# Attention's finish, moved by group of heads into the blocks of later groups

## The chip, the cores and the metric

The kernel runs on one core of a Trainium2 chip. It is one program of 63205 instructions, launched once. The metric is the device time of one execution in microseconds (us); lower is better. The engines are TensorE (PE in the profile, its weight loads PEld), VectorE (DVE), ScalarE (ACT), GpSimd (POOL) and SyncE (SP), which issues most DMAs. Each runs its own instructions in order and waits on semaphores for the others.

## What is computed

Four transformer layers in a row over x of 4 batches, 1024 tokens and 256 channels. Each layer is a normalisation and then the sum of the input, a mixing part and a feed-forward part:

```python
xn = _layernorm(x, axis=-1)
x = x + attention_i(xn) + ffn_i(xn)          # i = 0, 1, 2, 3
```

Layers 0, 1 and 3 mix by causal attention; layer 2 mixes by a recurrence and isn't touched here. The core of the three, per head:

```python
p = softmax(mask(q @ k.T * scale))
out = p @ v
```

Layer 0 has 16 heads of 16 channels and no output projection: its `out` is added to x as it is. Layer 3 has 16 heads and `out @ w_out.T + b_out`. Layer 1 is differential attention, with 8 pairs of maps over values of 32 channels:

```python
y = softmax(q1 @ k1.T) @ v - lam * softmax(q2 @ k2.T) @ v
y = (y @ wo.T) * 0.8
```

## The kernel before

`attention` (L770) is one stage of the program. It runs twelve times: four batches each of layer 0 (L2794), layer 1 (L2833) and layer 3 (L2957). A stage is a block of instructions for each engine, fully unrolled, and ends in a barrier of all engines (L67), so that nothing of the next stage begins before the last instruction of this one. An earlier stage has made q, k and v of the batch and the other terms of the sum.

The heads are cut into groups that fill one PSUM bank with their transposed output: 4 groups of 4 maps in layers 0 and 3, 8 groups of 2 maps in layer 1. The queries are cut into two halves (c = 0 and c = 1) of 512, the keys into tiles (kt) of 128. A unit (L779) is one half of the queries, one group and one tile of keys; the first half has 4 tiles of keys for each group, all on the diagonal, the second half 8, of which the last 4 are. The order is half, group, tile. Two score pairs are a block of the loop (L909, L1009): a unit is a block in layers 0 and 3, half a block in layer 1, and so all three have 48 blocks, 16 in the first half and 32 in the second.

In block b TensorE makes the scores of block b (L846, into banks 4 to 7, two at a time) and multiplies the values of block b - 2 (L863) into bank 0 or 1, which a group's tiles accumulate into; layers 0 and 3 have the second score pair behind the values, layer 1 ahead of them. ScalarE takes the exponentials (L937), which frees the score banks. VectorE masks the tiles on the diagonal (L1020), and when a group's last tile is done it copies the group's sums, 128 x 512, out of bank 0 or 1 into `a.o` (`keep_sums`, L1002). The last row of each map's sums is the denominator, because the values carry a column of ones.

The finish turns these transposed sums into output rows:

- `turn` (L868): for one tile of 128 queries and four groups, four transposes into one bank (L881).
- `give` (L958): reciprocals of the denominators (L971, or L984 with the factor lambda at L985) and the multiplication into `a.y` (L972, or L986 to L988 for the two maps and their difference). In layer 0 also the addition to `m.acc` (L976).
- `turn_back` (L885) and `keep_back` (L952), layers 1 and 3: the tile's 256 channels are transposed back (L890) and copied (L956).
- `project` (L894) and `add` (L945): two products with the output weights (L897) and the addition to `m.acc` (L949).

All of it needs every group of the half. The finish of the first half is therefore spread over blocks of the second half from block 19 on, a piece to a block (`finishing`, L790): 4 pieces in layer 0, 12 in layer 3, 16 in layer 1. The finish of the second half is done in a row behind the last block (`in_a_row`, L791 and L1039); this stretch, from the last copy of sums to the last addition, is called the tail here. `a.o` holds all groups of a half and some more (6 or 11 places), `a.y` two tiles.

Two other jobs share the blocks. The next batch's normalisation (`NextNormalisation`, L312) runs on VectorE from block 0 (statistics, blocks 0 to 7; fourteen short steps of an inverse root, blocks 9 and 10; `vector_apply`, L374, two tiles a block, blocks 11 to 14), with four times four transposes by TensorE (`tensor_turn`, L383, blocks 12 to 15, banks 2 and 3 in turn) and their copies (`vector_keep`, L389, blocks 13 to 16). In layer 0 `combine` (L1004) adds the routed experts' rows to `m.acc` in blocks 15 to 22. `store_sums` (L113) issues the two stores of `m.acc` from SP, each when its four tiles are added.

Of the kernel before, what the change touches and what calls it, by code (L numbers as in the profile page):

```python
# [19 lines left out]
P = 128  # L20
# [28 lines left out]
NEXT_ROOT, NEXT_TURN = 10, 12  # L49
# [63 lines left out]
def store_sums(sp, m, dst, batch, added):  # L113


    for t in range(0, NT, TC):
        sp.wait_ge(added, t + TC)
        sp.dma_start(tiles_of(dst)[:, bass.ds(batch * NT + t, TC), :], m.acc[:, t:t + TC, :]).then_inc(m.stored[t // TC], 16)
# [193 lines left out]
class NextNormalisation:  # L312
# [457 lines left out]
def attention(nc, m, a, maps, width, wout, out_scale, batch, store=None, routed=None):  # L770
# [9 lines left out]
    n_units = len(units)  # L780
    last_of = [max(n for n, u in enumerate(units) if u[:2] == (c, g)) for c in range(NC) for g in range(groups)]
    halves = groups * P // CH
# [5 lines left out]
    spaced = [(step, j, half) for j in range(TC) for step, half in  # L788
              [("turn", half) for half in range(halves)] + ([("back", 0), ("project", 0)] if wout is not None else [])]
    finishing = {groups * TC // per_block + lag + 1 + i: place for i, place in enumerate(spaced)}  # L790
# [18 lines left out]
    with stage(nc, "scored", "exped", "masked", "summed", "evac", "turned", "steps", "given", "y_turned", "y_stored",  # L809
# [19 lines left out]
        def _(sp):  # L829
            if store is not None:  # L830
                sp.sem_clear(m.acc_in)
                ahead.sync_end(sp)
                store_sums(sp, m, store, batch, added)

        @block.tensor
        def _(pe):
# [31 lines left out]
            def turn(t, half):  # L868
                c, j = divmod(t, TC)
                u = halves * t + half  # L870
                if j == 0:
                    pe.wait_ge(evac, groups * (c + 1))
                    if c == 0 and half == 0 and ahead is not None:
                        pe.wait_ge(ahead.kept, NT // 2)
                if c == 0 and u >= 1:
                    pe.wait_ge(given, u)
                if c == 1 and u >= halves * TC + 4:
                    pe.wait_ge(given, u - 3)
                for i in range(TC):
                    group = c * groups + half * TC + i  # L880
                    last = pe.transpose(m.ps[:, turn_bank(u), i * P:(i + 1) * P],  # L881
                                        a.o[:, group % places, j * P:(j + 1) * P], m.ident[:, :])
                last.then_inc(turned, 1)

            def turn_back(t):  # L885
                pe.wait_ge(given, halves * (t + 1))
                if t >= 1:
                    pe.wait_ge(added, t if t < TC else t - 1)
                for k in range(KD):
                    last = pe.transpose(m.ps[:, project_bank(t), k * P:(k + 1) * P], a.y[:, t % 2, k * P:(k + 1) * P],  # L890
# [10 lines left out]
            def finish(piece, t, half):  # L901
                if piece == "turn":
                    turn(t, half)
# [5 lines left out]
            for block in range(n_blocks + lag):  # L909
# [9 lines left out]
                if ahead is not None and 0 <= block - NEXT_TURN < NT // 2:  # L919
                    ahead.tensor_turn(pe, block - NEXT_TURN, 2 + (block - NEXT_TURN) % 2)  # L920
                if block in finishing:
                    finish(*finishing[block])
            pe.wait_ge(exped, n_units * pairs)
            for piece, j in in_a_row:
                for half in range(halves if piece == "turn" else 1):
                    finish(piece, TC + j, half)
# [14 lines left out]
        def _(dve):  # L941
# [16 lines left out]
            def give(t, half):  # L958
                u = halves * t + half
                if half == 0 and wout is not None and t >= 2:  # L960
                    dve.wait_ge(y_turned, t - 1)
                if u >= 1:
                    dve.wait_ge(given, u)
                sums = m.ps[:, turn_bank(u), :].rearrange("p (h c) -> p h c", c=width)
                heads = CH // width
                r = m.small[:, half * heads:(half + 1) * heads]
                y = a.y[:, t % 2, half * D // halves:(half + 1) * D // halves]
                dve.wait_ge(turned, u + 1)
                if maps == 4:
                    y3 = y.rearrange("p (h c) -> p h c", c=HD)  # L970
                    step(dve.reciprocal(r, sums[:, :, HD]))  # L971
                    dve.tensor_tensor(y3, sums[:, :, 0:HD], r.unsqueeze(2).broadcast_to([P, NM, HD]),  # L972
                                      ALU.mult).then_inc(given, 1)
                    if wout is None:
                        dve.wait_ge(given, u + 1)
                        dve.tensor_tensor(m.acc[:, t, :], m.acc[:, t, :], y, ALU.add).then_inc(added, 1)  # L976
                else:
                    vd = 2 * HD
                    pair = sums.rearrange("p (h s) c -> p h s c", s=2)
                    r2 = r.rearrange("p (h s) -> p h s", s=2)  # L980
                    y3 = y.rearrange("p (h c) -> p h c", c=vd)
                    z3 = a.z[:, half, :].rearrange("p (h c) -> p h c", c=vd)
# [2084 lines left out]
```

## Time and profile before

| | us |
|---|---|
| median of 3 runs | 4310.5 (4308.81 to 4316.56) |
| profiled execution, its span | 4408.9 |
| TensorE busy in it | 3614.8 (82%) |
| VectorE busy | 2660.9 (60%) |
| ScalarE busy | 1796.8 (41%) |
| GpSimd busy | 812.8 (18%) |
| mean granted share of TensorE's clock | 0.910 |

The profiled execution is one of its own, beside the timed runs, and the only time known of it is its span from the first instruction to the last. Its times are microseconds from the span's start. Busy times of matmuls overlap, as they are pipelined. In rows of the timeline the brackets at the end say how long the engine had been idle and what released it; rows of instructions that follow closely are merged (x4) under the first one's start. The granted clock is the share of full speed that TensorE had: 1.00 is 2.4 GHz, 0.50 is 1.2 GHz.

### The profile page before, as it was taken

To read this page: it belongs to the slowest core of one execution; us is meant where nothing else is said; L and a number is where in the kernel's file an instruction comes from. 1 tells how busy PE (TensorE), PEld (TensorE's weight loads), DVE (VectorE), ACT (ScalarE), POOL (GpSimd) and SP (SyncE) were. 2 spreads that over 40 slices of the span, in tenths; PEclk is the share of its full clock that TensorE was granted. 3 is DMA by queue.
4 is the path that set the end of the run, shared out by engine and by line. 5 is a ranking of instruction groups with operands and counts; after the bars stand their busy time and mean duration, and the time that the engine had idled before them with its cause. 6 is when DMAs were issued, how large, how long until landed. Compare 5 with 4: busy or idle time off the path is not lost. (4 is left out here: it accounts for less than half of the span.)

```text
span 4408.9 us, 63205 instructions
## 1 busy us (share of the span) xinstructions
PE 3614.8 (82%) x23244; PEld 2169.4 (49%) x23244; DVE 2660.9 (60%) x5896; ACT 1796.8 (41%) x2806; POOL 812.8 (18%) x1018
## 2 busy tenths in 40 slices
PE   5876787778768888888894988887988988898897
PEld 3423334335166373554732656655653653663672
DVE  5756666657567474664756555454765665664764
ACT  2262361452645546354453444343035126216216
POOL 3012111120122020110201233232311210220220
PEclk8987897888889999999996999998999999999999
DMA  5411403214140000000002000002000000000000
GB/s 190 122 43 63 130 30 112 86 62 131 30 154 1 6 25 6 25 1 29 1 6 79 5 24 29 10 20 79 1 1 30 1 1 30 1 1 30 1 1 11
DMA packets 147091, 177.14 MB, mean 40 GB/s; under 512 B 16384, under 2 KB 123392, under 8 KB 146688
## 3 DMA queue, kind: packets, MB, share of 16 engines
q1 hardware_dynamic: 139008, 153.81, 11.1%
q0 software_dynamic: 6144, 16.79, 1.2%
q8 instruction: 187, 3.06, 0.3%
q10 hardware_dynamic: 1632, 2.49, 0.2%
q14 instruction: 120, 0.98, 0.1%
HBM read 126.40 MB, written 51.38 MB: 40 GB/s over the span
## 5 line engine op out<-in xcount | busy, mean ns | idle before, releaser
L741 DVE TENSOR_REDUCE arena<-ps 128x2 f32<-128x1024 f32 (+3 forms) x768 | 698.5, 951 | 160.9 <-PE ps L709 89.7
L937 ACT ACTIVATE arena<-ps 128x1024 f32<-128x1024 f32 (+3 forms) x768 | 575.6, 812 | 229.5 <-PE ps L846 177.9
L1020 DVE TENSOR_TENSOR arena<-arena,tri 128x256 f32<-128x256 f32 x512 | 208.5, 421 | 320.2 <-ACT arena L937 293.7
L846 PE MATMUL ps<-arena 64*128 64x512 f16 (+3 forms) x1536 | 258.1, 351 | 137.0 <-ACT arena L937 76.9
L937 ACT ACTIVATE attention<-ps 128x1024 f32<-128x1024 f32 (+3 forms) x384 | 287.9, 809 | 185.1 <-PE ps L846 185.1
L863 PE MATMUL ps<-arena 128*17 128x512 f32 (+3 forms) x3072 | 349.9, 530 | 11.3 <-DVE arena L1020 9.0
L2600 ACT ACTIVATE arena<-ps 128x256 f32<-128x256 f32 x192 | 63.6, 381 | 622.1 <-PE ps L2542 575.6
L846 PEld LDWEIGHTS ps<-arena 64*128 64x128 f16 x1536 | 70.9, 94 | 492.8 <-ACT arena L937 369.1
L863 PE MATMUL ps<-attention,live 128*33 128x512 f32 (+3 forms) x1536 | 290.1, 501 | 0.0
L709 PE MATMUL ps<-arena 64*128 64x512 f16 (+3 forms) x1536 | 237.8, 336 | 48.0 <-DVE arena L741 26.9
L1190 PE MATMUL ps<-gated_parts,weight_parts 128*128 128x256 f32 x1536 | 214.1, 294 | 46.0 <-DVE operands L1287 46.0
L493 PE MATMUL ps<-arena,xn_t 128*128 128x512 f32 (+1 forms) x512 | 205.4, 552 | 41.3 <-PEq L67 27.0
L1190 PEld LDWEIGHTS ps<-gated_parts,weight_parts 128*128 128x128 f32 x1536 | 196.4, 194 | 55.1 <-DVE operands L1287 53.7
L2675 POOL TENSOR_TENSOR arena<-arena 128x256 f32<-128x256 f32 x192 | 122.3, 637 | 536.5 <-DVE arena L2626 536.5
L2003 PE MATMUL ps<-ffn_parts,weights 128*128 128x512 f32 x512 | 157.3, 460 | 70.3 <-POOL ffn_parts L2345 38.4
L2530 PE MATMUL ps<-xn_t,arena 128*128 128x256 f32 x768 | 207.5, 393 | 1.8 <-DVE arena L2626 1.8
L705 PE MATMUL ps<-mask_col,mask_row 64*128 64x64 bf16 x2048 | 116.9, 195 | 63.1 <-DVE arena L741 51.6
L493 PEld LDWEIGHTS ps<-arena,xn_t 128*128 128x128 f32 x512 | 104.5, 214 | 124.1 <-issue 104.9
L2003 PEld LDWEIGHTS ps<-ffn_parts,weights 128*128 128x128 f32 x512 | 107.3, 213 | 109.5 <-POOL ffn_parts L2345 39.3
L1020 DVE TENSOR_TENSOR attention<-attention,tri 128x256 f32<-128x256 f32 x256 | 101.9, 421 | 95.0 <-ACT attention L937 94.1
L705 PEld LDWEIGHTS ps<-mask_col,mask_row 64*128 64x128 bf16 x2048 | 66.0, 95 | 185.3 <-DVE arena L741 92.8
L2530 PEld LDWEIGHTS ps<-xn_t,arena 128*128 128x128 f32 x768 | 137.6, 189 | 37.3 <-issue 15.7
(333 smaller groups left out, 6938.0 us busy)
## 6 DMA issues: line engine op xcount, KB each, us to landing
arena<-w_experts SPq DMA_DIRECT2D x128, 256.0 KB
acc<-sums SPq DMA_DIRECT2D x16, 1024.0 KB, 5.9
x_next<-sums SPq DMA_DIRECT2D x16, 1024.0 KB, 8.4
arena<-slots_x SPq DMA_DIRECT2D x32, 512.0 KB, 4.6
slots_y<-arena SPq DMA_DIRECT2D x32, 512.0 KB, 4.4
sums<-acc SPq DMA_DIRECT2D x24, 512.0 KB, 2.9
making<-basis SPq DMA_DIRECT2D x16, 768.0 KB, 6.4
slots_x<-arena SPq DMA_DIRECT2D x1, 4096.0 KB, 29.2
```

Of the source, the lines that this page charges most:

```text
L493: last = pe.matmul(m.ps[:, 2 * (t % 2) + j, 0:w], m.xn_t[:, k, t * P:(t + 1) * P], wqkv[:, k, c0:c0 + w], start=(k == 0), stop=(k == KD - 1))
L705: pe.matmul(out[:, odd, w - P + H * i:w - P + H * i + H], m.mask_row[half, i, :], m.mask_col[half, i, half], start=(i == 0), stop=False, s ...
L709: last = pe.matmul(out[:, odd, 0:w], a.q[half, pair, qt * P:(qt + 1) * P], a.k[half, pair, c * CH:c * CH + w], start=not diag, stop=True, ...
L741: dve.reduce_max(a.mp[:, 2 * j:2 * j + 2, qt, c], out[:, :, 0:w], AX.X).then_inc(self.pair_out, 1)
L846: last = pe.matmul(m.ps[:, 4 + 2 * (v % 2) + odd, q0:CH], a.k[half, pair, kt * P:(kt + 1) * P], a.q[half, pair, c * CH + q0:(c + 1) * CH], ...
L863: last = pe.matmul(m.ps[width * hh:width * hh + w, unit % 2, q0:CH], a.v[:, kt, vh, :], a.p[:, (pairs * n + hh // 2) % ring, hh % 2, q0:CH ...
L937: act.activation(a.p[:, v % ring, :, q0:CH], m.ps[:, b:b + 2, q0:CH], ACT.Exp, scale=HD ** -0.5).then_inc(exped, 1)
L1020: dve.tensor_tensor(diag, diag, keep, ALU.min).then_inc(masked, 1)
L1190: last = pe.matmul(m.ps[:, 4 + n % 2, j * QT:(j + 1) * QT], w[wp][:, k, i * P:(i + 1) * P], f.x[:, xp, k, columns(q)], start=(k, (wp, xp)) ...
L2003: last = pe.matmul(m.ps[:, pair("up", n) + j, :], wt[:, k, i * P:(i + 1) * P], f.x[:, q, k, chunk(c)], start=(k, q) == terms[0], stop=(k, ...
L2530: pe.matmul(part(n, j), wt[:, k, i * P:(i + 1) * P], m.xn_t[:, k, columns(q)], start=(j == 0 and k == 0), stop=False, skip_group_check=True)
L2675: pool.tensor_tensor(f.h[:, r, n % 3, :], f.h[:, r, n % 3, :], f.wb[:, r, columns(q)], ALU.mult).then_inc(weighted, 1)
```

## The change

The finish goes by group of heads instead of by tile of queries.

- `turn(u)` takes one group u of one half and transposes its four query tiles into bank 2. It stands at the end of the block behind the one in which the group's sums were copied (`turned_at`), for every group but the very last; that one is turned behind the last block. In layers 0 and 3 these are blocks 6, 10, 14, 18, 26, 34 and 42; in layer 1 blocks 4, 6, 8, ... 18 and then 22, 26, ... 46.
- `give(u)` divides that group's sums for all four tiles at once, into `a.y`, which now holds all eight tiles. In layer 0 it adds them to `m.acc`, 64 channels of four tiles. It runs on VectorE in the same block as the turn.
- Back and project go by tile as before. Those of the first half stand in blocks 19 to 26 (8 pieces), those of the second half in the tail, where project pieces of a tile follow the back of the next one and each tile has a bank of its own (4 to 7).
- `a.o` has two places. `keep_sums` waits for the turn of the group two before.
- The next normalisation's turns stand in blocks 12, 14, 16 and 18, in bank 3 alone, each waiting for the copy of the one before.
- In layer 0 `combine` waits for the gives issued ahead of it, and the stores count eight group additions instead of eight tiles.

```diff
-NEXT_ROOT, NEXT_TURN = 10, 12
+NEXT_ROOT, NEXT_APPLY, NEXT_TURNS = 10, 11, (12, 14, 16, 18)
...
+        self.buffers = 1 if root_by_vector else 2
...
-        if i >= 2:
-            pe.wait_ge(self.kept, i - 1)
+        if i >= self.buffers:
+            pe.wait_ge(self.kept, i - self.buffers + 1)
...
-    in_a_row = [(step, k - d) for k in range(TC + 2) for step, d in (("project", 2), ("turn", 0), ("back", 1))
-                if 0 <= k - d < TC and (wout is not None or step == "turn")]
+    turned_at = [last // per_block + lag + 1 for last in last_of]
+    group_at = {block: u for u, block in enumerate(turned_at) if block < n_blocks + lag}
+    begin = turned_at[groups - 1] + 1
+    spaced = [(step, j) for j in range(TC) for step in ("back", "project")] if wout is not None else []
+    finishing = {begin + i: place for i, place in enumerate(spaced)}
+    in_a_row = [(step, k - d) for k in range(TC + 1) for step, d in (("back", 0), ("project", 1))
+                if 0 <= k - d < TC and wout is not None]
...
     def turn_bank(u):
-        return 2 if u < halves * TC else 4 + u % 4
+        return 2
     def project_bank(t):
-        return 3 if t < TC else 2 + t % 2
+        return 3 if t < TC else 4 + t % TC
...
+            def turn(u):
+                pe.wait_ge(evac, u + 1)
+                if u >= 1:
                     pe.wait_ge(given, u)
+                for j in range(TC):
+                    last = pe.transpose(m.ps[:, turn_bank(u), j * P:(j + 1) * P], a.o[:, u % places, j * P:(j + 1) * P],
+                                        m.ident[:, :])
                 last.then_inc(turned, 1)
...
-                if ahead is not None and 0 <= block - NEXT_TURN < NT // 2:
-                    ahead.tensor_turn(pe, block - NEXT_TURN, 2 + (block - NEXT_TURN) % 2)
+                if ahead is not None and block in NEXT_TURNS:
+                    ahead.tensor_turn(pe, NEXT_TURNS.index(block), 3)
+                if block in group_at:
+                    turn(group_at[block])
                 if block in finishing:
                     finish(*finishing[block])
+            turn(n_groups - 1)
             pe.wait_ge(exped, n_units * pairs)
             for piece, j in in_a_row:
...
+            def give(u):
+                c, g = divmod(u, groups)
+                sums = m.ps[:, turn_bank(u), :]
+                r = m.small[:, (u % 2) * NM:(u % 2) * NM + TC * maps]
+                dve.wait_ge(turned, u + 1)
                 if u >= 1:
                     dve.wait_ge(given, u)
+                y = a.y[:, c, :, g * D // groups:(g + 1) * D // groups]
...
                 if unit >= places:
-                    dve.wait_ge(turned, halves * TC)
+                    dve.wait_ge(turned, unit - places + 1)
...
+                    given_before = sum(at < block for at in turned_at)
+                    dve.wait_ge(added, given_before)
                     combine(block - COMBINED)
...
-                    if 0 <= block - NEXT_TURN - 1 < NT // 2:
-                        ahead.vector_keep(dve, block - NEXT_TURN - 1, 2 + (block - NEXT_TURN - 1) % 2)
+                    if block - 1 in NEXT_TURNS:
+                        ahead.vector_keep(dve, NEXT_TURNS.index(block - 1), 3)
...
+                if block in group_at:
+                    give(group_at[block])
                 if block in finishing:
                     finish(*finishing[block])
+            give(n_groups - 1)
...
-    a.o = ar.take(groups + groups // 4 + 1, CH)
-    a.y = ar.take(2, D)
+    a.o = ar.take(2, CH)
+    a.y = ar.take(NC, TC, D)
```

## Rows read from the trace of the kernel before

**Rows 1.** The page's first part: the span of the profiled execution.

```profile
span 4408.9 us, 63205 instructions
```

**Rows 2.** Windows: length, busy time of each engine, granted clock; first half of layers 1, 3.

```profile
1411.80:1442.30 30.50, 28.03 (x194) 9.93 (x192) 25.07 (x80) 20.68 (x32) 0.00 (x0) 0.89 0.00 1
...
1418.00:1431.00 13.00, 13.00 (x102) 4.69 (x100) 10.60 (x39) 10.39 (x16) 0.00 (x0) 0.99 0.01 2
1431.00:1444.00 13.00, 11.83 (x88) 4.64 (x86) 12.45 (x35) 7.74 (x12) 0.00 (x0) 1.00 0.00 1
...
3278.00:3289.00 11.00, 8.60 (x92) 2.17 (x84) 9.39 (x39) 9.70 (x16) 0.00 (x0) 1.00 0.01 1
```

**Rows 3.** Groups of instructions by line, VectorE, 1418 to 1431 us.

```profile
L1002 DVE COPY attention<-ps 128x512 f32<-128x512 f32 x4 | 2.7, 676 | 0.0
```

**Rows 4.** Timeline (start, duration, engine, line): a turn among layer 1's blocks.

```profile
1461.76 0.65 PE L881 MATMUL ps<-ident,attention 128*128 128x128 f32 x4
...
1462.35 0.61 PE L846 MATMUL ps<-live 64*128 64x512 f16 x4
```

**Rows 5.** Timeline, VectorE: copies of a group's sums, layer 1's second half.

```profile
1466.53 0.69 DVE L1002 COPY attention<-ps 128x512 f32<-128x512 f32 x1
...
1477.58 0.69 DVE L1002 COPY attention<-ps 128x512 f32<-128x512 f32 x1
...
1507.37 0.69 DVE L1002 COPY attention<-ps 128x512 f32<-128x512 f32 x1 [4.04 <-PE ps L863]
...
1516.18 0.69 DVE L1002 COPY attention<-ps 128x512 f32<-128x512 f32 x1 [4.04 <-PE ps L863]
```

**Rows 6.** Timeline: the tail of layer 1, first batch.

```profile
1523.63 0.69 DVE L1002 COPY attention<-ps 128x512 f32<-128x512 f32 x1 [2.67 <-PE ps L863]
...
1525.23 0.21 DVE L984 RECIPROCAL small<-ps 128x8 f32<-128x8 f32 x1 [0.91 <-PE ps L881]
...
1526.26 0.29 DVE L988 TENSOR_TENSOR attention<-attention 128x128 f32<-128x128 f32 x1
...
1531.07 2.07 PE L897 MATMUL ps<-arena,attention 128*128 128x256 f32 x4 [2.66 <-DVE attention L956]
...
1546.82 0.42 DVE L949 SCALAR_TENSOR_TENSOR acc<-ps,acc 128x256 f32<-128x256 f32 x1 [2.17 <-PE ps L897]
```

**Rows 7.** Timeline: the tail of layer 3, last batch.

```profile
4392.80 0.69 DVE L1002 COPY arena<-ps 128x512 f32<-128x512 f32 x1 [0.62 <-PE ps L863]
...
4394.40 0.26 DVE L971 RECIPROCAL small<-ps 128x16 f32<-128x16 f32 x1 [0.91 <-PE ps L881]
...
4395.18 0.44 PE L890 MATMUL ps<-ident,arena 128*128 128x128 f32 x2 [0.47 <-DVE arena L972]
...
4396.31 1.13 PE L897 MATMUL ps<-arena 128*128 128x256 f32 x4 [0.70 <-DVE arena L956]
...
4397.27 0.60 PE L881 MATMUL ps<-ident,arena 128*128 128x128 f32 x4
...
4405.06 0.42 DVE L949 SCALAR_TENSOR_TENSOR acc<-ps,acc 128x256 f32<-128x256 f32 x1 [1.22 <-PE ps L897]
```

**Rows 8.** Timeline: the tail of layer 0, first batch.

```profile
311.09 0.69 DVE L1002 COPY arena<-ps 128x512 f32<-128x512 f32 x1 [0.62 <-PE ps L863]
...
313.40 0.42 DVE L976 TENSOR_TENSOR acc<-acc,arena 128x256 f32<-128x256 f32 x1
...
316.66 0.42 DVE L976 TENSOR_TENSOR acc<-acc,arena 128x256 f32<-128x256 f32 x1
```

**Rows 9.** One line's waits, L383: releaser, us in all, times.

```profile
  DVE xn L374: 87.4, 53
```

**Rows 10.** Windows: tail of layer 1, the stage behind it, tail of layer 3.

```profile
1524.40:1547.30 22.90, 13.28 (x56) 10.10 (x56) 12.76 (x48) 0.00 (x0) 0.00 (x0) 0.79 0.00 1
...
1549.40:1555.00 5.60, 5.52 (x10) 3.12 (x11) 1.29 (x2) 2.43 (x3) 2.14 (x4) 0.51 0.63 193
...
4393.50:4405.50 12.00, 7.55 (x40) 5.49 (x40) 5.74 (x16) 0.00 (x0) 0.00 (x0) 1.00 0.01 2
```

More of the change, by code:

```diff
@@ L780, in attention @@
     n_units = len(units)
+    n_groups = NC * groups
     last_of = [max(n for n, u in enumerate(units) if u[:2] == (c, g)) for c in range(NC) for g in range(groups)]
-    halves = groups * P // CH
     per_block = 2 // pairs
@@ L832, in _ @@
                 ahead.sync_end(sp)
-                store_sums(sp, m, store, batch, added)
+                store_sums(sp, m, store, batch, added, NT if wout is not None else n_groups)
         @block.tensor
@@ L866, in values @@
                 last.then_inc(summed, 1)
[L868 to L875, printed above, removed]
-                    pe.wait_ge(given, u)
[L877 to L882, printed above, removed]
+            def turn(u):
+                pe.wait_ge(evac, u + 1)
+                if u >= 1:
+                    pe.wait_ge(given, u)
+                for j in range(TC):
+                    last = pe.transpose(m.ps[:, turn_bank(u), j * P:(j + 1) * P], a.o[:, u % places, j * P:(j + 1) * P],
+                                        m.ident[:, :])
                 last.then_inc(turned, 1)
             def turn_back(t):
-                pe.wait_ge(given, halves * (t + 1))
-                if t >= 1:
-                    pe.wait_ge(added, t if t < TC else t - 1)
+                pe.wait_ge(given, groups * (t // TC + 1))
+                if t == 0 and ahead is not None:
+                    pe.wait_ge(ahead.kept, NT // 2)
+                if 1 <= t < TC:
+                    pe.wait_ge(added, t)
                 for k in range(KD):
-                    last = pe.transpose(m.ps[:, project_bank(t), k * P:(k + 1) * P], a.y[:, t % 2, k * P:(k + 1) * P],
+                    last = pe.transpose(m.ps[:, project_bank(t), k * P:(k + 1) * P], a.y[:, t // TC, t % TC, k * P:(k + 1) * P],
                                         m.ident[:, :])
@@ L899, in project, with finish @@
                 last.then_inc(projected, 1)
-            def finish(piece, t, half):
-                if piece == "turn":
-                    turn(t, half)
+            def finish(piece, t):
                 if piece == "back":
@@ L918, in _ @@
                     score(2 * block + 1)
[L919 to L920 removed]
+                if ahead is not None and block in NEXT_TURNS:
+                    ahead.tensor_turn(pe, NEXT_TURNS.index(block), 3)
+                if block in group_at:
+                    turn(group_at[block])
                 if block in finishing:
                     finish(*finishing[block])
+            turn(n_groups - 1)
             pe.wait_ge(exped, n_units * pairs)
             for piece, j in in_a_row:
[L925 to L926 removed]
+                finish(piece, TC + j)
         @block.scalar
@@ L1036, in _ @@
                         keep_sums(last_of.index(n))
+                if block in group_at:
+                    give(group_at[block])
                 if block in finishing:
                     finish(*finishing[block])
+            give(n_groups - 1)
             for piece, j in in_a_row:
-                for half in range(halves if piece == "turn" else 1):
-                    finish(piece, TC + j, half)
+                finish(piece, TC + j)
 def attention_live(ar, heads, vd):
@@ L1061, in attention_memory @@
     a = Memory()
-    a.o = ar.take(groups + groups // 4 + 1, CH)
-    a.y = ar.take(2, D)
+    a.o = ar.take(2, CH)
+    a.y = ar.take(NC, TC, D)
     a.yt = ar.take(2, D)
```

56 lines of the change are left out of this document (23 added, 33 removed).

## The prediction

> **What bounds the kernel now.** I read the page first, then the timeline of one attention stage of each kind (layer 1, layer 3, layer 0), then windows over its parts, and last who waited for whom. The profiled execution spans 4408.9 us [rows 1], 98 us above the median of 4310.5 us of the three timed runs. I work out microseconds gained and lost in the profile and take the same number off the median; the attention stages repeat within a few hundredths from batch to batch, so nothing is scaled.
>
> The attention function runs twelve times: four batches each of layer 0 (no output projection), layer 1 (pairs of maps, so twice as many groups) and layer 3. Each stage has three parts with different limits.
>
> In the first half of the queries (blocks 0 to 15) every block is on the diagonal and carries masks, and VectorE also prepares the next normalisation. In layer 1, between 1418 and 1431 us TensorE is busy for all of 13.00 us and VectorE for 10.60; four groups pass, seen by the four copies of L1002 [rows 2, 3]. In the 13 us behind it VectorE is at 12.45 and TensorE is waiting at times [rows 2]. Layer 3 has VectorE at 9.39 of 11 us and ScalarE at 9.70 [rows 2]. So nothing is much idle there, and VectorE least towards the end of the half. That is where the change puts work.
>
> In the second half (blocks 16 to 47) the transposes stand on TensorE's path in layer 1: a turn of four began at 1461.76 and the next score at 1462.35, 0.59 us later [rows 4]. While the old finish ran, a group took 11.05 us from copy to copy (1466.53 to 1477.58); with nothing added it took 8.81 (1507.37 to 1516.18) [rows 5]. The difference of 2.24 us is two turns (1.18) and one back and project (1.06): TensorE pays all of it.
>
> The third part is the tail behind the last copy. Nothing overlaps it, as the next stage starts behind a barrier. It lasts from 1524.32 to 1547.24 in layer 1 (22.9 us) [rows 6], from 4393.49 to 4405.48 in layer 3 (12.0 us) [rows 7] and from 311.78 to 317.08 in layer 0 (5.3 us) [rows 8]. VectorE and TensorE take turns in it, each waiting for the other.
>
> **What the tails give.** The change leaves one turn and one give there, and in layers 1 and 3 the four backs, projects and adds. In layer 1 the first give of the old tail starts at 1525.23 and ends at 1526.55, 2.23 us after the copy's end [rows 6]. Behind a give I use layer 3's first tile: back at 4395.18, project 1.13 us later at 4396.31, TensorE free for the next instruction 0.96 us after that, the project itself done after 1.13 [rows 7]. The four projects no longer wait for a give between them, since all four tiles of y are ready; a back of two transposes, half of 0.59 or 0.3 us, goes between [rows 4]. So from the first back to the last add: 1.13 + 2 x (0.96 + 0.3) + 0.96 + 1.13 + 0.05 + 0.42 = 6.2 us. VectorE's copy and add, about 0.4 us each per tile, fit beside that. Layer 1: 2.23 + 0.05 + 6.2 = 8.5 us, 14.4 less. Layer 3: its give starts at 4394.40 and the back follows 1.69 us after the copy's end [rows 7], so 7.9 us, 4.1 less. Layer 0: the first add begins at 313.40 and ends at 313.82, the last begins at 316.66 [rows 8]; three sets of 1.09 go, 3.3 us. Four batches: 4 x (14.4 + 4.1 + 3.3) = 87 us.
>
> **What the blocks pay.** The number and size of the instructions stay: as many transposes, reciprocals and multiplies of as many elements, in another order. The question is only what lies beside them.
>
> Layer 1, first half: six groups are turned in blocks 4 to 14. A give occupies VectorE for 1.32 us (1525.23 to 1526.55) [rows 6]. In blocks 4, 6 and 8 VectorE has (13.0 - 10.6) / 4 = 0.6 us free per group and TensorE none [rows 2, 3]; the bounds are TensorE's 0.59 and the whole give of 1.32. I take 0.85, near 1.32 - 0.6 with something for the misfit: 2.6 us. In blocks 10, 12 and 14 VectorE is full and pays 1.32 each, 4.0 us, but two of the next normalisation's copies of transposed tiles leave for the second half (the turns move to blocks 12, 14, 16, 18); they are of the size of the L1002 copy, 0.68 us in this window, about 0.6 of it exposed [rows 3]: minus 1.2. Sum 5.4 us.
>
> Layer 1, second half: nine turns (blocks 16 to 46) where eight were, plus two of the normalisation's turns that come from the first half: 3 x 0.59 = 1.8 us [rows 4]. Backs and projects are as many as before. Layer 1 pays 7.2 us of its 14.4 and gains 7.2 a batch, 29 us.
>
> Layer 3: a give holds VectorE for 0.78 us (4394.40 to 4395.18) [rows 7]. Block 6 pays 0.65, as all three engines are near full [rows 2], between nothing and 0.78; block 10 pays 0.78; block 14 pays 0.78 less the two copies that leave, minus 0.4. Second half: again four turns, four backs, four projects, plus two normalisation turns of 0.59, part of it in the short gaps that TensorE has while ScalarE is the limit: 0.5 (nothing to 1.2). Sum 1.5, gain 2.6 a batch, 10 us.
>
> Layer 0: the give has an add of its own, 1.09 us [rows 8], and so blocks 6 and 10 pay 0.9 and 1.1, block 14 nothing, the second half 0.5. Sum 2.5, gain 0.8 a batch, 3 us.
>
> Queues: the first store on SP waits for the first half's sums, which come earlier in every layer; the last store still follows the tail. GpSimd's queue isn't touched. The new wait in the combine of layer 0 is for gives that are ahead of it on the same engine, and costs nothing but the last one's write. The buffer for sums shrinks to two; the copy then waits for the turn of the group two before, which is at least two blocks old.
>
> Together 29 + 10 + 3 = 42 us, so 4310.5 - 42 = about 4268 us; the profile would go to about 4367.
>
> **A wait that TensorE gets.** Each turn in a block now waits for its own group's copy, one block old, and the next block's scores stand behind it in TensorE's queue; ScalarE waits for these, and VectorE's masks for ScalarE. Such a wait exists already: the normalisation's transposes (L383) waited 53 times for VectorE, 87.4 us, 1.65 us each [rows 9]. I expect the new one to be short, as TensorE passes a block of scores and values between the copy and the turn, and the time in which VectorE is late is already in the sum.
>
> **TensorE's clock.** Layer 1's old tail was granted 0.79 on average, partly the lower level of 1.2 GHz: four matmuls of a project took 2.07 us there against 1.13 in layer 3's tail, which was granted 1.00 with TensorE busy 7.55 of 12.00 us [rows 6, 7, 10]. The stage behind layer 1's tail began at 0.51 [rows 10]. The new tail is denser than layer 3's old one, so I expect the full level. The Trainium skill, "TensorE: Matmul & The Clock Gate", Part 1, says that the throttled state is the default and that activity releases it. By that rule the denser tail should hold the clock, and the trace agrees for the two tails above; but the rule also speaks against the change where VectorE makes TensorE idle in the first half, and that is the second rival below.
>
> **The rivals.**
> 1. The first half hides more: VectorE's gaps take the gives in, and only TensorE's 0.59 counts. Layer 1 then pays 6 x 0.59 - 1.2 + 1.8 = 4.1, layer 3 about 0.5 and layer 0 about 0.5: 4 x (10.3 + 3.6 + 2.8) = 67 us, 4244 us. For it speaks that VectorE's free time in blocks 2 to 8 is scattered rather than none; against it the 12.45 of 13 us behind [rows 2]. If the next stage in layer 1 also starts at the full level, up to 2.8 us more in three batches.
> 2. TensorE is granted the lower level in the new tails or in the stalls ahead of them. A project of 2.07 instead of 1.13 [rows 6, 7] makes a tail of four about 4 us longer: 8 x 4 = 32 us, 4300 us. For it: layer 1's old tail. Against: layer 3's.
> 3. On the other side: the wait of the turn for the copy. There are 24 turns in layer 1's first halves (six by four) and 24 in layers 0 and 3 (three by eight). If each costs a round through VectorE of 1.65 us [rows 9] beyond what I counted, 48 x 1.65 = 79 us, and the kernel takes 4268 + 79 = 4347 us. It decides from 42 / 48 = 0.9 us a turn on. For it: VectorE is the late engine exactly where half of these turns are. Against: VectorE works on through that time, so the wait is mostly the same time counted twice.
>
> **How the numbers follow.** Forecast 0.5; rival 1 0.2; rival 2 0.13; rival 3 0.1, and 0.07 that the costs of the blocks come out near the gain of the tails. Under 0.2% (8.6 us) a measurement of this kernel can't tell a difference from none. Faster: 0.5 + 0.2 + 0.13 and little of the rest, 0.83; same 0.07; slower 0.1. The range reaches from rival 1 with some of its clock gain, 4238, to rival 2 with a little more, 4302; what is left out is rival 3 and the far ends.
>
> **What would show it.** In the changed profile: tails of about 8.5, 7.9 and 2.0 us; layer 1's first half (30.5 us from its first exponential to the first of the second half [rows 2]) at about 36, layer 3's longer by about 1; copies of layer 1 in the second half 8.81 + 0.59 = 9.4 us apart in its last groups [rows 5]; in the groups with backs and projects more. Rival 1: layer 1's first half under 34. Rival 2: granted clocks below 1.00 in the tails. Rival 3: the turn's line with waits for the copy (L1002) of over 1 us each, and a first half over 40. I am wrong outright if the tails aren't shorter, or if the second halves grow by more than 4 us.

## The result and the profile after

The changed kernel takes 4265.4 us (median of four runs, 4261.5 to 4270.3) against 4312.5 for the kernel before: a ratio of 0.989, 95% interval 0.988 to 0.991, or 47 us less. The point was 4268, the range 4238 to 4302.

The page's first part and the windows of the changed kernel (columns as in [rows 2]: first half and tail of layer 1, the stage behind it, two tails of layer 3):

```profile
span 4265.8 us, 63393 instructions
...
1307.00:1341.40 34.40, 30.25 (x210) 11.45 (x208) 29.25 (x105) 20.67 (x32) 0.00 (x0) 0.91 0.01 2
...
1426.10:1435.60 9.50, 7.16 (x28) 5.27 (x28) 4.45 (x14) 0.00 (x0) 0.00 (x0) 0.82 0.01 2
1437.80:1443.40 5.60, 5.55 (x33) 4.53 (x34) 2.15 (x4) 2.82 (x4) 2.14 (x4) 1.00 0.61 192
3229.90:3238.40 8.50, 7.03 (x28) 5.15 (x28) 3.99 (x10) 0.00 (x0) 0.00 (x0) 0.80 0.01 2
3914.30:3921.50 7.20, 5.48 (x28) 4.05 (x28) 3.80 (x10) 0.00 (x0) 0.00 (x0) 1.00 0.00 0
```

Layer 1's first half went from 30.5 to 34.4 us [rows 2] (forecast: about 36), its tail from 22.9 to 9.5 [rows 6] (8.5), layer 3's from 12.0 to 8.5 or 7.2 [rows 7] (7.9), and the stage behind layer 1's first tail starts at the full level instead of 0.51 [rows 10]. Inside layer 1's tail (timeline; start, duration, engine, line):

```profile
1425.43 0.69 DVE L998 COPY attention<-ps 128x512 f32<-128x512 f32 x1 [2.28 <-PE ps L866]
1426.18 0.66 PE L876 MATMUL ps<-ident,attention 128*128 128x128 f32 x4 [0.79 <-DVE attention L998]
1426.88 0.21 DVE L982 RECIPROCAL small<-ps 128x8 f32<-128x8 f32 x1 [0.75 <-PE ps L876]
...
1428.34 0.63 PE L887 MATMUL ps<-ident,attention 128*128 128x128 f32 x4 [1.50 <-DVE attention L986]
...
1429.27 2.06 PE L894 MATMUL ps<-arena,attention 128*128 128x256 f32 x4 [0.30 <-DVE attention L953]
...
1431.55 1.62 PE L894 MATMUL ps<-arena,attention 128*128 128x256 f32 x4
...
1435.18 0.43 DVE L946 SCALAR_TENSOR_TENSOR acc<-ps,acc 128x256 f32<-128x256 f32 x1 [0.47 <-PE ps L894]
```

One turn, one give, then the four projects close behind each other: the order that the prediction describes. The first project takes 2.06 us instead of 1.13 [rows 7], the next 1.62.

In layer 1's second half, VectorE's copies of a group's sums:

```profile
1357.79 0.69 DVE L998 COPY attention<-ps 128x512 f32<-128x512 f32 x1 [0.90 <-PE ps L866]
1369.48 0.69 DVE L998 COPY attention<-ps 128x512 f32<-128x512 f32 x1 [0.90 <-PE ps L866]
...
1408.00 0.69 DVE L998 COPY attention<-ps 128x512 f32<-128x512 f32 x1 [3.65 <-PE ps L866]
1417.40 0.69 DVE L998 COPY attention<-ps 128x512 f32<-128x512 f32 x1 [3.65 <-PE ps L866]
```

They lie 9.40 us apart where only a turn runs, against 8.81 before [rows 5]: one turn more, as forecast (9.4). Where backs and projects run they lie 11.69 apart, against 11.05: one turn and two backs and projects stand there now, where two turns and one back and project stood.

For the sums I use a second profiled execution of the kernel before (control_before, below), since the one shown at first ran 95 us longer for a reason outside the change. The table is worked out from the starts of the exponentials and the ends of the last copy and the last add: us of all four batches. "First" is the first half, "second" from there to the last copy, "tail" from there on.

| | layer 0 first / second / tail | layer 1 | layer 3 | span |
|---|---|---|---|---|
| before (control_before) | 126.1 / 227.5 / 21.2 | 123.8 / 327.9 / 89.3 | 124.2 / 239.4 / 48.0 | 4313.6 |
| after | 131.0 / 235.7 / 7.7 | 138.5 / 338.7 / 38.0 | 126.0 / 240.7 / 32.8 | 4265.8 |
| difference | +4.9 / +8.2 / -13.5 | +14.7 / +10.8 / -51.3 | +1.8 / +1.3 / -15.2 | -47.8 |

Tails give 80.0 us, first halves pay 21.4 and second halves 20.3. These make 38.3; the other 9.5 us of the span went in the stages between, 5.4 of them in the three that follow layer 1's first three tails. The sums of the first halves are less sure than the others: between the two profiles of the kernel before they differ by 1.4 us in layer 1 and by 3.0 in layer 3.

### The profile page after: what moved, and what is told of

It reads as the page before. It is cut to its first block and busy times, and to the rows that moved or that the text cites. A ratio compares the mean times of both kernels' runs of the same rounds, so it can differ in the third digit from the quotient of the medians.

```text
span 4265.8 us, 63393 instructions
## 1 busy us (share of the span) xinstructions
PE 3578.0 (84%) x23244; PEld 2158.0 (51%) x23244; DVE 2660.2 (62%) x5896; ACT 1795.8 (42%) x2806; POOL 813.8 (19%) x1018
## 3 DMA queue, kind: packets, MB, share of 16 engines
q1 hardware_dynamic: 139008, 153.81, 11.3%
## 5 line engine op out<-in xcount | busy, mean ns | idle before, releaser
L2239 DVE TENSOR_TENSOR mixes<-mixes,ps 128x512 f32<-128x512 f32 x64 | 43.6, 686 | 185.9 <-ACT mixes L2138 185.8
L2626 DVE TENSOR_TENSOR arena<-arena,ps 128x256 f32<-128x256 f32 x192 | 79.9, 416 | 119.9 <-ACT arena L2600 119.9
L1369 POOL TENSOR_TENSOR gated_parts<-operands,gated_parts 128x256 fp32r<-128x256 f32 x128 | 96.9, 758 | 296.0 <-ACT gated_parts L1229 296.0
```

The costliest lines, as they stand in the source:

```text
L1369: pool.tensor_tensor(f.h[:, 1, n % H_SLOTS, :], f.inter[:, n % 3, :], f.h[:, 0, n % H_SLOTS, :].bitcast(F32), ALU.subtract).then_inc(low, 1)
```

## The experiments

In the expectations, A is the account on record: the first half pays because VectorE is full there, and the turn's wait for its group's copy is mostly that same time. W says that this wait has a price of its own (the third rival), T that only TensorE's time for the turns counts. Where two kernels are compared, the first halves of the three layers are added up.

**control_before.** The kernel before, unchanged, profiled again.

> The kernel before once more, for a second profile. In the first one the three first halves of layer 0 lasted 43 to 46 us against 29 to 32 in layer 3, which has the same blocks, and the span stood 98 us above the timed runs. Both theories expect a span near 4311 us, layer 0's first halves near 31 to 34 us, and the parts of layers 1 and 3 as before within 0.5 us. If the long first halves return, the comparison of layer 0 by the two traces stands as it is.

4315.3 us, span 4313.6. Layer 0's first halves take 30.8 to 32.1 us here, where the first profile has 42.9 to 46.1. The comparison above stands on this trace.

**x2_spread_only.** The kernel before with the normalisation's turns spread as in the change, the finish as it was.

```diff
+NEXT_TURNS = (12, 14, 16, 18)
...
-                if ahead is not None and 0 <= block - NEXT_TURN < NT // 2:
-                    ahead.tensor_turn(pe, block - NEXT_TURN, 2 + (block - NEXT_TURN) % 2)
+                if ahead is not None and block in NEXT_TURNS:
+                    ahead.tensor_turn(pe, NEXT_TURNS.index(block), 3)
```

> The kernel before with one part of the change alone: the next normalisation's turns in blocks 12, 14, 16 and 18, in one bank, instead of 12 to 15 in two. The finish stays by tile. Theory A (the gain comes from the short tails, and the blocks give about half of it back): no tail changes, the first halves lose about 1.5 us each, the second halves gain about 1, so 4305 to 4315 us. Rival N (the gain comes from spreading these turns): near the changed kernel, 4265 to 4280 us.

4307.5 us, ratio 0.999 (0.998 to 1.000). First halves fall by 18.5 us to 355.6, second halves rise by 14.8 (6.1 in layer 1, 5.3 in layer 0, 3.5 in layer 3). So this part of the change only moves time, and the rest is the finish. Against this kernel the finish alone costs the first halves 395.5 - 355.6 = 39.9 us: 21.6 in layer 1, 11.4 in layer 0, 6.9 in layer 3.

**x4_norm_late.** The changed kernel with the next normalisation moved from the first half into the second, where VectorE has time.

```diff
-NEXT_ROOT, NEXT_APPLY, NEXT_TURNS = 10, 11, (12, 14, 16, 18)
+NEXT_SPREAD, NEXT_ROOT, NEXT_APPLY, NEXT_TURNS = 24, 26, 32, (33, 35, 37, 39)
-                    if block == NT:
+                    if block == NEXT_SPREAD:
```

> The changed kernel with the next normalisation's root, application, turns and copies moved from blocks 8 to 19 to blocks 24 to 40, behind the first half's backs and projects; its statistics stay. Theory A (the first half pays for the gives because VectorE is full of the normalisation there, beside 0.59 us of TensorE for each turn): layer 1's first half falls from 34.5 to about 30.3 us and its second half grows by 1.2, layer 3's falls from 31.5 to about 28.5 and layer 0's from 32.7 to about 28.5, where block 16 (4.6 us) falls to 1.8 too; together 4225 us, 4215 to 4240. Rival W (the first half pays because TensorE's turn waits for a copy that is only one block old): the waits stay, 4255 to 4265 us.

4214.5 us, ratio 0.977 (0.976 to 0.979), 51 us under the changed kernel, just below A's range; W as this expectation puts it falls. First halves fall from 395.5 to 341.6 us. (Two waits around the normalisation's bank had to be put elsewhere; the diff leaves them out.) That the load of VectorE there is worth much is shown; whose load it is, x9_before_norm_late tells.

**x5_turn_late.** The changed kernel with each turn one block later, so that TensorE has a block of slack behind the copy. Three places for the sums are needed for it.

```diff
-    turned_at = [last // per_block + lag + 1 for last in last_of]
+    turned_at = [last // per_block + lag + 2 for last in last_of]
-    a.o = ar.take(2, CH)
+    a.o = ar.take(3, CH)
```

> The changed kernel with every turn and give one block later, with three places for the sums instead of two, so that the copy a turn needs is two blocks old. Theory A: the wait is the time in which VectorE is late anyway; TensorE waits elsewhere, and the time stays within 8 us of the changed kernel, 4257 to 4273 us. Rival W: the waits for the copy (79 of them, 83 us in the changed kernel's trace) go, the first halves fall by 2 us and more, and the kernel takes 4235 to 4250 us.

4231.0 us, ratio 0.981 (0.979 to 0.983): 34 us under the changed kernel, more than even W forecast, and A falls. First halves lose 18.5 us, second halves 19.4 (9.5 in layer 0, 8.4 in layer 1), tails 3.4, and the stages between take 5.3 more. Only the first halves show the wait. In the changed kernel TensorE's matmuls stood for the copy in 20 turns there, 23.5 us in all; here it is 8 turns and 5.4 us, and in the second halves no turn's matmul stands for it in either kernel. The tails' 3.4 us are mostly the clock's: three of layer 3's four tails ran at 1.00 here, one in the changed kernel. What shortens the second halves stays open. The edit also parts each turn from the normalisation's turn that stood in the same block (16 and 18 in layer 1), and no run tells the two apart. How the wait goes is seen in layer 3's block 6. The changed kernel (timeline):

```profile
3491.06 0.10 PEld L849 LDWEIGHTS ps<-arena 64*128 64x128 f16 x2 [0.85 <-ACT arena L934]
3491.07 0.28 PE L849 MATMUL ps<-arena 64*128 64x256 f16 x2
3491.23 0.67 DVE L998 COPY arena<-ps 128x512 f32<-128x512 f32 x1
3491.39 0.60 ACT L934 ACTIVATE arena<-ps 128x512 f32<-128x512 f32 x1 [0.39 <-PE ps L849]
...
3491.95 0.66 PE L876 MATMUL ps<-ident,arena 128*128 128x128 f32 x4 [0.61 <-DVE arena L998]
...
3492.55 0.23 PE L849 MATMUL ps<-arena 64*128 64x128 f16 x2
...
3492.82 0.38 ACT L934 ACTIVATE arena<-ps 128x256 f32<-128x256 f32 x1 [0.83 <-PE ps L849]
```

x5_turn_late, the same block:

```profile
3462.20 0.34 PE L849 MATMUL ps<-arena 64*128 64x256 f16 x4
3462.36 0.67 DVE L998 COPY arena<-ps 128x512 f32<-128x512 f32 x1
3462.47 0.13 PEld L866 LDWEIGHTS ps<-arena 128*17 128x17 f32 x8 [0.16 <-issue]
3462.47 0.84 PE L866 MATMUL ps<-arena 128*17 128x384 f32 x8
3462.52 1.37 ACT L934 ACTIVATE arena<-ps 128x512 f32<-128x512 f32 x3 [0.39 <-PE ps L849]
...
3463.40 0.66 PE L876 MATMUL ps<-ident,arena 128*128 128x128 f32 x4
```

The copy runs from 3491.23 on, just after the start of the block's last scores, and TensorE stands 0.61 us at the turn; the next scores stand behind the turn, and ScalarE waits 0.83 us for them. With a block of slack, TensorE works on scores and values instead, the turn waits for nothing and ScalarE's three exponentials follow without a break. Blocks 6 and 7 together take 2.90 us instead of 3.64 (2.35 before the change).

**x3_half_later.** The changed kernel with the first half's turns and gives pushed to block 16 and later (more places for the sums).

```diff
+    for u in range(n_groups - 1):
+        turned_at[u] = max(turned_at[u], 16, turned_at[u - 1] + 1 if u else 0)
```

> The changed kernel with the first half's turns and gives moved behind the first half: group u is turned in block 16 + u at the earliest, one a block, and the sums have 6 or 11 places again; backs and projects follow. Theory W (a turn costs 0.59 us of TensorE at most, and beside it the wait for a copy that VectorE makes late): the copies are old there, so first halves near those with only the normalisation's turns spread (about 30, 29 and 30 us in layers 0, 1 and 3), second halves longer than the changed kernel's by up to 3.5 us in layer 1 and 1 us in layers 0 and 3, less the waits in blocks 16 and 18; 4232 to 4250 us. Theory A (VectorE's time): first halves the same, the same total within the second half's 0.59 a turn, so 4235 to 4255 us. Rival T (TensorE's time alone, wherever it stands): as the changed kernel, 4258 to 4270 us.

4242.5 us, ratio 0.983 (0.982 to 0.985). T falls: the same transposes in other blocks are 23 us cheaper. First halves are 358.8 us, second halves 826.8, 11.6 more than in the changed kernel. A and W both allow this, so it doesn't tell them apart.

**x6_copy_first.** The changed kernel with the copy of the sums ahead of the normalisation's steps in each block, which should shorten the turn's wait.

```diff
+                for n in range(per_block * (block - lag), per_block * (block - lag + 1)):
+                    if n in last_of:
+                        keep_sums(last_of.index(n))
                 if ahead is not None:
...
-                for n in range(per_block * (block - lag), per_block * (block - lag + 1)):
-                    if n in last_of:
-                        keep_sums(last_of.index(n))
```

> The changed kernel with one thing in another order on VectorE: in each block the copy of a group's sums stands ahead of the normalisation's steps instead of behind them. No work is added or taken away. Theory W: the copy that the next block's turn waits for comes earlier, by up to 1.4 us in block 9, so the waits for it shrink and the kernel takes 4240 to 4258 us. Theory A (VectorE is full, and the order doesn't matter): 4260 to 4270 us. Against both, the copy itself waits for its block's values, and what stood ahead of it now waits too: then over 4270 us.

4275.8 us, ratio 0.992 (0.990 to 0.993): 10 us slower than the changed kernel, though the wait shrank; this is the third outcome that was written down. The waits of TensorE's matmuls at the turn in the changed kernel (releaser, us in all, times; the twelve turns in the tails have 9.6 us of each kernel's):

```profile
  DVE arena L998: 24.3, 24
  DVE attention L998: 8.8, 8
```

and in x6_copy_first, the turn's first and then those of the normalisation's transposes, L384 (23.6 us, 10 times, in the changed kernel):

```profile
  DVE arena L998: 11.1, 24
  DVE attention L998: 3.8, 8
...
  DVE xn L375: 48.4, 13
```

The turn's waits for the copy fell by 33.1 - 14.9 = 18 us and the normalisation's rose by 25. In layer 1's block 12 one sees the exchange (timeline):

```profile
1589.42 0.68 DVE L998 COPY attention<-ps 128x512 f32<-128x512 f32 x1
1590.02 0.73 DVE L375 TENSOR_SCALAR xn<-x_next,norm 128x256 f32<-128x256 f32 x2
...
1590.80 0.66 PE L384 MATMUL ps<-ident,xn 128*128 128x128 f32 x4 [2.60 <-DVE xn L375]
1591.30 0.60 PE L876 MATMUL ps<-ident,attention 128*128 128x128 f32 x4
...
1592.15 0.87 ACT L934 ACTIVATE attention<-ps 128x512 f32<-128x512 f32 x2 [3.98 <-PE ps L849]
```

On TensorE's queue the normalisation's transposes stand ahead of the turn, and what feeds them now comes later on VectorE's. The block took 5.70 us instead of 3.96. Shortening one of two waits in a queue gained nothing here, because the other grew by more.

**x7_norm_late_turn_late.** x4_norm_late and x5_turn_late together.

> Both edits that helped: the normalisation's root, application and turns behind the first half (blocks 24 to 40), and every turn and give one block later with three places for the sums. Theory W: with VectorE at leisure the turn still waits for a copy one block old in layers 0 and 3 (blocks 6, 10 and 14, where 0.7 us was gained each when the turn stood a block later); 24 turns at 0.7 us, and nothing in layer 1: 4197 us, 4190 to 4205. Theory A: once VectorE has time the wait costs nothing, 4210 to 4218 us.

4196.2 us, ratio 0.973 (0.972 to 0.974), the fastest of all. That is 18 us under x4_norm_late, and so the wait has a price also where VectorE is at leisure; A, which puts the wait down to VectorE's load, falls a second time. 11.3 of the 18 us are in the first halves, nearly all in layers 0 and 3 (5.7 and 5.2). That is where x4_norm_late has the matmuls of 24 turns standing for the copy, 9.4 us in all, and this kernel none; in layer 1's first halves neither has any.

**x8_combine_late.** The changed kernel with layer 0's combine starting in block 20 instead of 15 (the first store of the sums waits for one group more, which the diff leaves out).

```diff
-COMBINED = 15
+COMBINED = 20
```

> The changed kernel with layer 0's additions of the routed experts in blocks 20 to 27 instead of 15 to 22; the first store waits for one more group. In the changed kernel block 16 of layer 0 takes 4.6 us where layer 3 takes 2.3, and the normalisation's turn waits 2.2 us there for a copy that stands behind two of these additions. If that is the cause: block 16 falls to about 2.3 us in four batches, 4253 to 4259 us. If it is the gives of layer 0 (which add to the sums themselves): block 16 stays, 4261 to 4269 us.

4258.0 us, ratio 0.987 (0.986 to 0.989), as expected. Layer 0's second half falls from 235.7 to 228.0 us, its value before the change (227.5), and block 16 from 4.60 to 2.68 us. What was there in the changed kernel (layer 0's block 16, timeline):

```profile
235.68 1.00 DVE L1002 SCALAR_TENSOR_TENSOR acc<-arena,acc 128x256 f32<-128x256 f32 x2
...
237.40 0.68 DVE L390 COPY xn_t<-ps 128x512 f32<-128x512 f32 x1
238.00 2.04 DVE L1002 SCALAR_TENSOR_TENSOR acc<-arena,acc 128x256 f32<-128x256 f32 x4
...
238.23 1.08 PE L384 MATMUL ps<-ident,xn 128*128 128x128 f32 x4 [2.17 <-DVE xn_t L390]
...
239.89 4.06 ACT L934 ACTIVATE arena<-ps 128x1024 f32<-128x1024 f32 x4 [2.67 <-PE ps L849]
```

The spread turns share one bank, so a turn waits for the copy (L390) of the one before. That copy stands behind the combine's products (L1002) on VectorE, and TensorE and ScalarE wait for it, 2.17 and 2.67 us.

**x9_before_norm_late.** The kernel before with only the normalisation moved late; the finish as it was.

```diff
-NEXT_ROOT, NEXT_TURN = 10, 12
+NEXT_SPREAD, NEXT_ROOT, NEXT_APPLY, NEXT_TURNS = 24, 26, 34, (36, 38, 40, 42)
```

The rest of the edit, left out here, places the calls and waits by these numbers; the tiles are applied in blocks 34 to 37, two to a block.

> The kernel before with only the next normalisation moved into the second half (spread in block 24, root steps in 25 and 26, applied in 34 to 41, turns in 36, 38, 40, 42), the finish as it was. It tells what of the 51 us that x4_norm_late gained over the changed kernel belongs to the normalisation by itself. If the normalisation's own load in the first half is the price (N): the first halves fall from 374 us to about 304, worked out as x4_norm_late's 122.4 in layer 1 less six turns of 0.59 in four batches (108) and x7_norm_late_turn_late's 104 in layers 0 and 3 less three turns of 0.55 in four batches (98 each); the second halves rise by about 15 us, as when the turns alone were moved: 4312 - 70 + 15 = about 4257 us (4245 to 4270). If it is the crowding of normalisation and finish in the same blocks (I): without the finish there the normalisation finds gaps, and the time is 4290 to 4308. By N the change's own gain on top of it is x4_norm_late's 4214.5 less this time, about -42; by I it is -75 or more.

4277.0 us, ratio 0.992 (0.990 to 0.994), between the ranges of N and I. First halves are 300.8 us (N: 304), but second halves rise by 33, not 15, to 828.2. So 35 of the 51 us of x4_norm_late belong to the normalisation and could be had without the change, and the other 16 come only with both. With the normalisation late the change brings 4277.0 - 4214.5 = 62 us, again between N's 42 and I's 75; with the turn late too it is 81, against 47 as it was made. The finish alone costs the first halves x4_norm_late's 341.6 less 300.8, 40.8 us, in all as much as beside the full VectorE (39.9). By layers it isn't the same: layer 1 pays 15.2 us instead of 21.6, layer 3 13.6 instead of 6.9, layer 0 12.0 instead of 11.4. With the turn late too it is 330.3 - 300.8 = 29.5 us, on average 0.61 for each of the 48 turns, near TensorE's 0.59 [rows 4]. The windows of layer 1's first half in this kernel and in the changed one (second batch each; the fourth figure is VectorE's busy time):

```profile
1554.00:1580.70 26.70, 25.39 (x178) 8.53 (x176) 18.57 (x46) 20.66 (x33) 0.00 (x0) 0.88 0.00 1
```

```profile
1559.40:1593.90 34.50, 30.35 (x211) 11.47 (x208) 29.26 (x105) 20.67 (x32) 0.00 (x0) 0.91 0.00 1
```

Without the gives and with only the statistics of the normalisation, VectorE is busy for 18.57 of 26.7 us, against 29.26 of 34.5; TensorE rises from 88 to 95% and sets the pace.

## Why the prediction came out where it did

The time fell 3 us from the point, and that is luck in part: the tails gave 7 us less than forecast and the second halves cost 9 more, the first halves cost 12 less, and 9.5 came from stages that the sum left out.

**The tails (forecast 87, measured 80).** The mechanism was right: layer 0 gave 3.4 us a batch (3.3), layer 3 3.8 (4.1), layer 1 12.8 (14.4). The step that failed is "I expect the full level". In layer 1's first tail TensorE's granted clock was 0.50, the lower level, for 3.4 us from 1429.32 on. The same happened in seven of the eight new tails of layers 1 and 3, though they are denser than layer 3's old ones, which were granted 1.00 (TensorE busy for 7.03 of 8.5 us in the first of layer 3, against 7.55 of 12.0 [rows 10]); that a denser tail holds the level didn't come true. With it layer 1's tails took 9.5 us and layer 3's 8.5; the one tail at 1.00 took 7.2 in layer 3, and in x4_norm_late two tails of layer 1 at 1.00 took 7.8. So the sums, 8.5 and 7.9, were 0.7 us too long, and the lower level cost 1.3 to 1.7 us a tail: the second rival in small, where it had 4. Another 0.6 a batch comes from the start: the old tails of layer 1 are 22.3 us on average, and I had taken one of 22.9 [rows 6]. That stages repeat within a few hundredths, as the prediction says, doesn't hold for these tails (21.9 to 23.0 in control_before) nor for the first halves (29.2 to 32.1 in layer 3 in the first profile).

**The first halves (forecast 33.6, measured 21.4).** Forecast 5.4, 1.0 and 2.0 us a batch in layers 1, 3 and 0; measured 3.7, 0.45 and 1.2. In layer 1's blocks 4, 6 and 8 I took 0.85 us between bounds of 0.59 and 1.32; a block took 2.59 us against 2.01 before, TensorE's 0.59, as the first rival says. For blocks 10, 12 and 14 the step "VectorE is full and pays 1.32 each" came out near in size: they took 2.06, 0.53 and 1.17 us more than in x2_spread_only, 3.8 for the 4.0. Its cause is shown for about half of that: without the normalisation (x4_norm_late against x9_before_norm_late) each of these blocks pays 0.58, TensorE's time, so that the other 2.0 of the 3.8 us come from the normalisation beside it, most of them in block 10, where the turn stands for its late copy (below). In layers 0 and 3 the charge to VectorE fails. There the finish costs the first halves 25.6 us with VectorE at leisure, and 14.7 when the turn comes a block later (x7_norm_late_turn_late). What is paid is TensorE's time for the turn and the stand of the turn for a copy that is not yet made. Why layer 3 pays less beside the normalisation than without it isn't shown. What leaves the first halves, two turns of the normalisation and their copies, was 18.5 us in x2_spread_only, 1.5 a stage, where I had put 1.2 on layers 1 and 3.

**The wait (third rival).** Its price was misread. The 87.4 us in 53 waits [rows 9] add up the idle times of TensorE's matmuls and of its weight loads before the same transposes, and the first of them stand ahead of all attention (timeline of the first profile):

```profile
18.53 1.97 PE L383 MATMUL ps<-ident,xn 128*128 128x128 f32 x8 [18.53 <-DVE xn L374]
```

Inside the attention the matmuls waited 16 times, 15.5 us, 0.97 each instead of 1.65; the rival's sum would have been 47 us instead of 79. The 79 waits and 83 us in the expectation of x5_turn_late are such a sum too, with the tails in it. By the matmuls alone 20 of the 48 turns in the first halves waited for the copy, 23.5 us, 1.18 each.

"The wait is mostly the same time counted twice" is the step that the runs refute. The wait cost about what it lasted: x5_turn_late took 18.1 us of it away and the first halves fell by 18.5; x7_norm_late_turn_late took away the last 9.4 of x4_norm_late and they fell by 11.3. That is 18.5 / 48 = 0.39 us a turn, under the 0.9 from which the change would have lost. Of the rival's two signs only one came: waits of over 1 us, but a first half of 34.4 us in layer 1 and not 40. The forecast had no term for the wait and charged VectorE's time instead. Layer 1's block 10 shows it. The copy stands behind seven steps of the normalisation's root (the last of them L364 here), and TensorE at the turn:

```profile
1328.38 0.17 DVE L364 TENSOR_TENSOR norm<-norm 128x8 f32<-128x8 f32 x1
1328.46 0.69 DVE L998 COPY attention<-ps 128x512 f32<-128x512 f32 x1
...
1329.20 0.66 PE L876 MATMUL ps<-ident,attention 128*128 128x128 f32 x4 [1.41 <-DVE attention L998]
...
1330.12 0.87 ACT L934 ACTIVATE attention<-ps 128x512 f32<-128x512 f32 x2 [2.35 <-PE ps L849]
```

That block took 4.07 us (2.01 before), and 2.01 in x5_turn_late, where the turn costs in block 11.

**The second halves (forecast 11, measured 20.3).** Layer 1 paid 2.7 us a batch instead of 1.8 and layer 3 0.3 instead of 0.5. The step that missed is "the second half 0.5" in layer 0: it paid 2.05. The cause is the one bank of the normalisation's turns beside the combine; x8_combine_late gave 7.7 of the 8.2 us back, and 5.3 of them are seen in x2_spread_only without the new finish. I had looked at the combine's own new wait, which costs nothing that shows, and not at what stands behind the combine on VectorE's queue. x5_turn_late's 9.5 us in the same place are not told apart from this: there block 16 took 2.08.

**By layer**, the gain forecast was 29, 10 and 3 us in layers 1, 3 and 0; it was 25.8, 12.1 and 0.4. The stages between gave 9.5 us that the forecast left out of its sum: 5.4 behind layer 1's tails, which it named for the first rival alone, and 4.1 that stay unexplained. Without them the time would have come out at about 4275, 7 us over the point.

## What to carry to other kernels

When a step is moved into a loop, price it by what its queue stands behind at the new place, and give it a block of slack from the step that feeds it: here the edit was worth 34 us, of which 18.5 go with the waits that it removed. Before a sum of waits is used as a price, look which unit waited and where: of the 83 us here all but 23.5 were weight loads or stood in the tails. Then take the cause away, as a wait that is shortened can come back at another line of the same queue. A stretch that nothing overlaps, like the tail ahead of the barrier, gives back nearly its whole length, and work that can run late belongs where the engine has room: the fastest kernel, x7_norm_late_turn_late, only reorders, and stands at 0.973 of the kernel before.

## What was not expected of the hardware

Tails with the same instructions ran at different granted clocks: layer 3's first at 0.80, with 3.4 us at the lower level, its third at 1.00 throughout (both in the windows at the top). In x2_spread_only, which has the old tails, three of layer 3's four had such a stretch and took 13.4 us, against 12.0 for all four before. In layer 1's first tail TensorE had worked for only 1.71 of the 4.30 us ahead of the fall, by the windows of the changed kernel:

```profile
1425.00:1429.30 4.30, 1.71 (x15) 0.99 (x11) 2.42 (x8) 0.00 (x0) 0.00 (x0) 1.00 0.02 4
1429.30:1433.10 3.80, 3.80 (x11) 3.03 (x12) 1.10 (x3) 0.00 (x0) 0.00 (x0) 0.55 0.00 0
```

The Trainium skill, "TensorE: Matmul & The Clock Gate", Part 1, has the lower state as the default that activity releases; the fall behind the sparse stretch agrees, the tail at 1.00 shows that this sparse stretch doesn't always lead to it.

The first profile of the kernel before ran 95 us longer than the second. In layer 0's first halves ScalarE stood while GpSimd issued the gathers, with a releaser that the profile calls remote, and the other engines waited for it (timeline of that first profile):

```profile
223.73 1.73 ACT L937 ACTIVATE arena<-ps 128x1024 f32<-128x1024 f32 x2 [3.21 <-remote]
...
233.67 1.30 ACT L937 ACTIVATE arena<-ps 128x768 f32<-128x768 f32 x2 [8.21 <-remote]
```

These pauses make 49 us in the four first halves (175.5 against 126.1); the rest of the 95 lies outside the attention. What held ScalarE is not settled.
